# Expert stage without its second turn, and a wait of GpSimd for TensorE's product of a later group

## The chip, the cores and the metric

The kernel runs on one core of one Trainium2 chip. The time is device microseconds of one execution. Engines are named as in the profile: PE (TensorE), DVE (VectorE), ACT (ScalarE), POOL (GpSimd) and SP (SyncE, which issues most plain DMAs).

## The reference

The input is 128 images. A patch convolution turns each into 169 tokens of 128 numbers. Then four residual steps follow:

```python
h = tok_ref(x, ...)                                    # patch convolution: 128 x 169 x 128
h = h + attn0(layernorm(h), positions, values, ...)    # softmax over 256 neurons by distance
h = h + ffn0(layernorm(h), weight)                     # both operands scaled and rounded to fp8
h = h + attn1(layernorm(h))                            # softmax(h h^T / sqrt(512)) h, image by image
h = h + moe(layernorm(h), ...)                         # shared expert + 6 of 64 routed experts
```

The last step is the one that the change touches. `router_logits` pick six experts a token, with a gate each. An expert keeps the tokens that come first up to a capacity. For each expert:

```python
hg = einsum('ecd,efd->ecf', expert_in, w_gate)         # 128 -> 64
hu = einsum('ecd,efd->ecf', expert_in, w_up)           # 128 -> 64
expert_out = einsum('ecf,edf->ecd', silu(hg) * hu, w_down)   # 64 -> 128
sparse = segment_sum(gate * expert_out, token)         # back to the tokens
```

## The kernel before

All 21632 token rows are worked on in tiles of 128 rows; four tiles are a group (`TG`). A first part, to some 640 us, does the convolution and the neuron attention. Then comes `back`, in two stages.

**The braid** interleaves two kinds of work by a table of numbers: image pairs (kind 'b': fp8 product, self-attention; 64 steps) and router groups (kind 'r': norm, router, shared expert, the place of each row in its experts' lists; 43 groups, two in every three steps). `place_of(r, LATE)` gives the step in which router group r starts; LATE is 6. As soon as a router group's places are known, POOL sends each of its rows to six lists in memory (`scatter`, L1080: 1014 indirect DMAs `xed<-xr,idxs`). Ahead of the braid, DVE fills a few constant columns (L1685 to L1697), for which PE makes one small product (`first_rows`, L1326).

**The expert stage** goes through the lists in 1080 tiles, in 270 groups. `pipeline(engine, 0, NQ, parts)` makes each engine run a list of parts in every step; a part with lag n works on the group n steps back. The parts before are:

- SP: `load_rows` L1145, `xin<-xed`, four buffers.
- PE: `turn_e` (lag 0, four transposes into PSUM), `up` (lag 1, L1301: the rows stand, both weights wgu of the expert stream by; out is 128 rows x 128), `down` (lag 3, L1319), `turn_hh` (lag 2, L1310: four transposes of the activated 128x64 tiles).
- ACT: `copy_xe` (lag 0, L1459, `xeT`), `tanh_e` (lag 1, L1465), `copy_y` (lag 3, L1474: scales the four products by the gates into `yo`, four buffers, and so waits until the rows of the group four earlier have landed).
- DVE: `act_e` (lag 1, L1807 and L1811: the activation from tanh and the products), `copy_hT` (lag 2, L1816: the second turn, out of PSUM), `pick` (lag 0: gates and destinations).
- POOL: `spread` L1092, four indirect DMAs `ytk<-yo,idxy` a group, each to its token's place. After each DMA comes a small write (`pace`, L1098), and the next DMA waits for it.

From step 205 on (SUMS - 1), in every second step the final sums of a router group are woven in (`add_up`; SP loads them with `load_y`); the last of these are made after the last `spread`.

Semaphores count groups: `dn_done` rises by one with each group's `down`, `yo_r` with each `copy_y`, `xeT_r` with each `copy_xe`. `entries` (L917) reads the four experts' numbers of a group into registers of an engine (TENSOR_LOAD).

Of the kernel before, what the change touches and what calls it, by code (L numbers as in the profile page):

```python
# [27 lines left out]
TG = 4  # L28
# [869 lines left out]
def back(nc, io, sb0, sem, bank, wide, c, h1d, h3d, h4d, xed, ytk, out):  # L898
# [106 lines left out]
    the = sb("the", [128, 2, TG, F])  # L1005
    ae = sb("ae", [128, TG, F])
    hh = sb("hh", [128, 2, TG, F])
    hT = sb("hT", [F, 2, TG, 128])
# [9 lines left out]
    for name in ("s_wt", "s_ws", "s_zr", "s_c", "s_c2", "s_h1",  # L1018
                 "mrs_r", "xq_r", "q_r", "xqb_r", "qt_done", "xqT_r", "ffn_done", "h2_r", "bnc",
                 "mvc_r", "sdb_r", "rb_r", "xn_r", "xt_done2", "xnT_r", "s_done", "e_r", "pv_done", "rzb_r", "h3_r",  # L1020
                 "bnd", "mvd_r", "sdc_r", "rc_r", "x4_r", "x4t_done", "x4T_r", "lo_done", "gate_done", "up_done", "lo_r", "top_r",
                 "rep_r", "mask_r", "nl_r", "cum_done", "slot_r", "valid_r", "dest0_r", "dest_r", "taken_r",
                 "dk_r", "zk_r", "idx_r", "which_r", "goal_r", "token_r", "ex_r", "d6_r", "e6_r", "s6_r", "den_r", "rden_r", "row_r",
                 "th_r", "sa_r", "hs_r", "sh_done", "h4_r",
                 "first_v", "first_p", "early_v", "early_p", "late_v", "late_p", "tab_ready", "tail_z", "paced",
                 "xet_done", "xeT_r", "geu_done", "the_r", "ae_r", "hh_r", "ht_done", "hT_r", "dn_done", "match_r", "found_r", "gi_r", "idxy_r", "yo_r",
                 "add1_r", "add2_r", "add3_r", "ot_r"):
        n[name] = sem(name)
# [19 lines left out]
    LATE = 6  # L1048
    WHOLE = (0, place_of(GA, LATE) + 1, LATE)
# [4 lines left out]
    eH = (wide[0][:, 0:512], wide[0][:, 512:1024])  # L1054
    eO = (wide[1][:, 0:512], wide[1][:, 512:1024])
    SP, PE = mybir.EngineType.SP, mybir.EngineType.PE

    with nc.Block() as block:
        @block.gpsimd
        def _(p):  # L1060
# [26 lines left out]
            def spread(q, slot, rnd):  # L1087
                p.wait_ge(n["idxy_r"], q + 1)
# [15 lines left out]
        def _(sp):  # L1104
# [32 lines left out]
            braid(sp, 0, place_of(GR + 2, LATE - 1) + 1, LATE - 1,  # L1137
# [56 lines left out]
        def _(pe):  # L1194
# [110 lines left out]
            def turn_hh(q, slot, rnd):  # L1305
                pe.wait_ge(n["hh_r"], q + 1)
                after(pe, n["hT_r"], q - 1)
                pe.nop(nofuse=True)
                for j in range(TG):
                    last = pe.transpose(eH[slot % 2][0:F, j * 128:(j + 1) * 128], hh[:, slot % 2, j, :], ident[:, :])  # L1310
                last.then_inc(n["ht_done"], 1)

            def down(q, slot, rnd):
                experts = entries(PE, texp, TG * q, TG, NE - 1)
                pe.wait_ge(n["hT_r"], q + 1)
                after(pe, n["yo_r"], q - 1)
                pe.nop(nofuse=True)
                for j, e in enumerate(experts):
                    last = pe.matmul(eO[slot % 2][:, j * D:(j + 1) * D], hT[:, slot % 2, j, :],  # L1319
                                     wdt[:, bass.ds(e, 1), :].rearrange("p o f -> p (o f)"), start=True, stop=True)  # L1320
# [22 lines left out]
            def lists_late():  # L1343
# [9 lines left out]
                for part in range(3):  # L1353
# [4 lines left out]

            first_rows()
            braid(pe, *WHOLE, [('r', 1, halves(shared_up)), ('b', 0, turn_q), ('b', 0, ffn), ('b', 1, turn_x),  # L1360
                               ('b', 1, scores), ('r', 1, halves(count)), ('r', 1, halves(shared_down)), ('b', 1, mix),
                               ('r', 0, turn_r), ('r', 0, halves(route))], 0, GR)
# [4 lines left out]
            pipeline(pe, 0, NQ, [(0, turn_e), (1, up), (3, down), (2, turn_hh)], ES)  # L1367

        @block.scalar
        def _(a):  # L1370
# [90 lines left out]

            def tanh_e(q, slot, rnd):
                a.wait_ge(n["geu_done"], q + 1)
                after(a, n["ae_r"], q - 1)
                a.activation(the[:, slot % 2, :, :], eG[slot % 2][:, :].rearrange("p (j f) -> p j f", j=TG)[:, :, 0:F],  # L1465
                             ACT.Tanh, scale=0.5).then_inc(n["the_r"], 1)
# [11 lines left out]
            braid(a, *WHOLE, [('r', 1, halves(tanh)), ('b', 0, norm_q), ('b', 1, root_x), ('r', 0, root_r), ('b', 0, copy_q),  # L1478
                              ('b', 1, copy_x), ('r', 1, probs), ('b', 1, expo), ('r', 0, halves(copy_x4))], 0, GR)
            pipeline(a, 0, NQ, [(0, copy_xe), (1, tanh_e), (3, copy_y)], EI)  # L1480

        @block.vector
        def _(v):

            v.wait_ge(n["s_c"], 2)
# [199 lines left out]
            link(v.tensor_copy(col[:, 12:13], eiota[:, 0:1]))  # L1685
            link(v.tensor_scalar(col[0:C, 5:6], col[0:C, 12:13], float(CR), None, ALU.mult))
            link(v.memset(col[C:C + 1, 12:13], 0.0))
            link(v.memset(col[C:C + 1, 2:3], 128.0 * 16384))
            link(v.memset(col[C:C + 1, 18:19], 128.0 * 16384))
            link(v.memset(col[C:C + 1, 8:9], float(ZR)))  # L1690
            link(v.memset(col[C:C + 1, 4:5], float(ZR)))
            link(v.tensor_copy(token[:, :], tokeni[:, :]))
            link(v.tensor_copy(jk[:, :, :].rearrange("p j k -> p (j k)"), jki[:, :]))
            link(v.tensor_scalar(col[0:C, 10:11], col[0:C, 5:6], 1.0, None, ALU.add))
            v.tensor_scalar(diag[:, :], ident[0:C, 0:C], col[0:C, 10:11], None, ALU.mult).then_inc(n["first_v"], 1)
            v.wait_ge(n["first_p"], 1)
            link(v.tensor_copy(first1[:, :], rB[:, 0:NE]))  # L1697
# [124 lines left out]
            braid(v, 0, CUT, LATE, order, 0, GR)  # L1822
# [22 lines left out]
            hidden = [(1, act_e), (2, copy_hT), (0, pick)]  # L1845
            pipeline(v, 0, NQ, hidden, EI, end=SUMS - 1)
            weave(v, SUMS - 1, NQ + 2, NQ, hidden, EI, SUMS - 1, [(0, add_up)], NS)
# [59 lines left out]
```

## Time and profile before

| What | us |
| --- | --- |
| Median of 3 runs (2 others) | 3646.54 (3642.78, 3652.78) |
| Profiled execution: its own time | 3642.3 |
| Its span, first to last instruction | 3640.4 |
| Mean granted clock of TensorE | 0.73 of full speed |
| Busy: PE, DVE, POOL, ACT | 2589.7, 2243.0, 2755.5, 1602.7 |
| POOL, `scatter` x1014: busy, idle before | 999.5, 342.5 |
| POOL, `spread` x1080: busy, idle before | 1080.6, 226.5 |
| PE, `turn_hh` x1080: busy | 204.5 |
| DVE, `copy_hT` x270: busy | 182.6 |

The busy times are means over stages with different work, so they do not tell which engine sets the length of a stage. The idle time before a group of instructions, with what ended most of it, tells that better: an engine whose idle time always ends by an event of its own is not waiting for the others.

### The profile page before, as it was taken

The numbers are of one execution on the slowest core, as the hardware profiler recorded it, in microseconds if no ns is written. First come the engines' busy times: TensorE is split into PE (matmuls) and PEld (weight loads), VectorE is DVE, ScalarE is ACT, GpSimd is POOL, SyncE is SP. The second block draws the span as 40 slices with busy tenths as digits, with TensorE's granted clock in tenths as the row PEclk, the third lists the DMA queues.
The fourth block names the chain that finished last, engine by engine and source line by source line (L and its number), as shares of the span: only waits on it lengthen the run. The fifth ranks groups of instructions, "written<-read, shape, count | busy, mean of one in ns | idle before, by whom it ended". The sixth has DMA issues, their size and how long they took to land. (4 is left out here: it accounts for less than half of the span.)

```text
span 3640.4 us, 70351 instructions
## 1 busy us (share of the span) xinstructions
PE 2589.7 (71%) x13821; PEld 1909.1 (52%) x13822; DVE 2243.0 (62%) x7707; ACT 1602.7 (44%) x4281; POOL 2755.5 (76%) x4607
## 2 busy tenths in 40 slices
PE   5898887577777777777775458888776667777750
PEld 4777775244344344444443247766655556666640
DVE  6999998466667766767766434444444444566645
ACT  5888886344444444444443133333333333333330
POOL 5777773038888888888888888888888888888880
PEclk8999998555656655655555577777899998877775
DMA  8777773313232323222222253333333433599828
GB/s 304 242 233 249 240 241 110 98 49 94 91 94 90 93 86 96 79 88 74 81 74 72 64 151 110 110 109 110 109 109 108 112 101 105 183 277 274 237 77 288
DMA packets 452407, 501.73 MB, mean 138 GB/s; under 512 B 68935, under 2 KB 406017, under 8 KB 440786
## 3 DMA queue, kind: packets, MB, share of 16 engines
q1 hardware_dynamic: 368066, 366.96, 33.9%
q0 software_dynamic: 83232, 126.60, 10.4%
q10 hardware_dynamic: 944, 6.63, 0.6%
q14 instruction: 142, 1.16, 0.1%
q8 instruction: 23, 0.38, 0.0%
HBM read 257.02 MB, written 264.08 MB: 143 GB/s over the span
## 5 line engine op out<-in xcount | busy, mean ns | idle before, releaser
L1080 POOL DMA_INDIRECT xed<-xr,idxs x1014 | 999.5, 986 | 342.5 <-POOL pace L1085 177.7
L1092 POOL DMA_INDIRECT ytk<-yo,idxy x1080 | 1080.6, 1001 | 226.5 <-POOL pace L1098 204.8
L1474 ACT ACTIVATE yo<-wide,gi 128x128 f32<-128x128 f32 x1080 | 307.8, 368 | 908.9 <-DMA ytk<-yo,idxy 873.2
L1807 DVE SCALAR_TENSOR_TENSOR ae<-the,bank 128x256 f32<-128x256 f32 x270 | 113.5, 420 | 680.3 <-ACT the L1465 678.0
L1301 PE MATMUL bank<-wgu,xeT 128*128 x2160 | 378.5, 330 | 195.8 <-ACT xeT L1459 171.9
L1319 PE MATMUL wide<-wdt,hT 64*128 x2160 | 370.7, 321 | 143.5 <-DVE hT L1816 142.9
L1301 PEld LDWEIGHTS bank<-wgu,xeT 128*128 128x128 f32 x2160 | 333.5, 236 | 246.5 <-issue 246.1
L1319 PEld LDWEIGHTS wide<-wdt,hT 64*128 64x128 f32 x2160 | 312.1, 219 | 195.9 <-issue 193.2
L585 POOL TENSOR_TENSOR weff<-w,gam 128x384 f32<-128x384 f32 x338 | 305.2, 936 | 10.5 <-DMA tokb<-in_tokb 9.1
L1235 PE MATMUL wide<-xn,e 128*128 128x128 f32 (+3 forms) x1024 | 255.6, 370 | 35.0 <-ACT e L1391 35.0
L1291 PE MATMUL bank<-ident,xin 128*128 128x128 f32 x1080 | 201.7, 319 | 48.0 <-DMA xin<-xed 48.0
L1224 PE MATMUL bank<-xnT 128*128 128x169 f32 (+1 forms) x512 | 202.7, 524 | 42.0 <-ACT xnT L1381 42.0
L596 POOL TENSOR_TENSOR big<-big,scb 128x1024 f32<-128x1024 f32 (+1 forms) x43 | 103.9, 2416 | 162.6 <-ACT big L728 162.6
L1235 PEld LDWEIGHTS wide<-xn,e 128*128 128x128 f32 (+3 forms) x1024 | 146.9, 190 | 143.2 <-issue 76.4
L1310 PE MATMUL wide<-ident,hh 128*64 128x128 f32 x1080 | 204.5, 321 | 0.0
L617 PE MATMUL bank<-weff,xs 128*128 128x128 f32 x1690 | 199.0, 278 | 0.5 <-POOL weff L585 0.5
L617 PEld LDWEIGHTS bank<-weff,xs 128*128 128x128 f32 x1690 | 195.0, 194 | 2.1 <-issue 2.1
L1459 ACT ACTIVATE xeT<-bank 128x512 f32<-128x512 f32 x270 | 165.5, 613 | 68.9 <-PE bank L1291 67.9
L1816 DVE COPY hT<-wide 64x512 f32<-64x512 f32 x270 | 182.6, 676 | 17.1 <-PE wide L1310 16.7
L1291 PEld LDWEIGHTS bank<-ident,xin 128*128 128x128 f32 x1080 | 159.7, 168 | 53.2 <-issue 48.5
L1435 ACT ACTIVATE x4T<-wide 128x512 f32<-128x512 f32 (+1 forms) x43 | 25.4, 590 | 313.7 <-PE wide L1243 313.7
L1224 PEld LDWEIGHTS bank<-xnT 128*128 128x128 f32 (+1 forms) x512 | 90.1, 233 | 127.2 <-issue 110.6
(322 smaller groups left out, 5391.3 us busy)
## 6 DMA issues: line engine op xcount, KB each, us to landing
xin<-xed SPq DMA_DIRECT2D x1080, 74.0 KB
ytk<-zeros SPq DMA_DIRECT2D x42, 1536.0 KB, 9.6
yg<-ytk SPq DMA_DIRECT2D x42, 1536.0 KB
xs<-in_xcol SPq DMA_DIRECT2D x42, 1280.0 KB, 6.7
ytk<-yo,idxy POOLq DMA_INDIRECT x1080
xed<-xr,idxs POOLq DMA_INDIRECT x1014
H<-in_ximg SPq DMA_DIRECT2D x4, 2704.0 KB, 19.1
h1d<-H SPq DMA_DIRECT2D x42, 256.0 KB, 8.9
```

Of the source, the lines that this page charges most:

```text
L585: ins = p.tensor_tensor(weff[:, slot, j, k0:k1, :], w5[:, k0:k1, :], gam[:, bass.ds(TG * g + j, 1), k0:k1].rearrange("p o c -> p (o c)").u ...
L617: pe.matmul(psY[slot][:, j * D:(j + 1) * D], xs[:, slot, j, k, :], weff[:, slot, j, k, :], start=(j == 0 and k == 0), stop=False)
L1080: p.indirect_dma_start(xed[:, :], bass.IndirectOffsetOnAxis(ap=idxs[:, slot, j, k:k + 1], axis=0), xr[:, slot, j, :], None, bounds_check=Z ...
L1092: p.indirect_dma_start(ytk[:, :], bass.IndirectOffsetOnAxis(ap=idxy[:, slot, j:j + 1], axis=0), yo[:, slot % ES, j, :], None, bounds_check ...
L1224: last = pe.matmul(dst, xnT[:, i, 128 * h:128 * h + m], xnT[:, i, 0:T], start=True, stop=True)
L1235: last = pe.matmul(pP[0:m, 256 * i + D * h:256 * i + D * h + D], e[0:m2, i, 128 * h:128 * h + m], xn[0:m2, slot, 2 * i + h2_, :], start=(h ...
L1291: last = pe.transpose(eT_[slot % 2][:, j * 128:(j + 1) * 128], xin[:, slot, j, 0:D], ident[:, :])
L1301: last = pe.matmul(eG[slot % 2][:, j * 128:(j + 1) * 128], xeT[:, slot % 2, j, :], wgu[:, bass.ds(e, 1), :].rearrange("p o f -> p (o f)"), ...
L1310: last = pe.transpose(eH[slot % 2][0:F, j * 128:(j + 1) * 128], hh[:, slot % 2, j, :], ident[:, :])
L1319: last = pe.matmul(eO[slot % 2][:, j * D:(j + 1) * D], hT[:, slot % 2, j, :], wdt[:, bass.ds(e, 1), :].rearrange("p o f -> p (o f)"), star ...
L1474: last = a.activation(yo[:, slot % ES, j, :], eO[slot % 2][:, j * D:(j + 1) * D], ACT.Copy, scale=gi[:, slot, j, 0:1])
L1816: v.tensor_copy(hT[:, slot % 2, :, :].rearrange("p j d -> p (j d)"), eH[slot % 2][0:F, :])\
```

## The change

- **No second turn.** `up` exchanges its operands: the weights now stand and the turned rows stream by, so the product comes out as 128 features x 512 rows and needs no `turn_hh` and no `copy_hT`. `tanh_e` and `act_e` work on 64x512 instead of 128x256, and `act_e` writes `hT` itself. The weights that stand are copies: ACT's new `copy_w` (lag 0, last in its step) copies the four experts' wgu into `wst` (two buffers), after reading their numbers into registers. `down` and `copy_y` move from lag 3 to lag 2.
- **A wait on POOL.** `spread` of every even group q first waits until `down` of group q+3 is done (`dn_done` at q+4).
- **The braid.** LATE goes from 6 to 5 on PE, ACT and DVE; SP's braid stays at 5. DVE's constants and PE's `first_rows` move from ahead of the braid to behind its first three steps (`FILLED`). ACT waits for tables and weights ahead of the expert stage.

```diff
-    LATE = 6
-    WHOLE = (0, place_of(GA, LATE) + 1, LATE)
+    LATE = 5
+    FILLED = 3
+    WHOLE = (FILLED, place_of(GA, LATE) + 1, LATE)
...
             def spread(q, slot, rnd):
+                if slot % 2 == 0:
+                    p.wait_ge(n["dn_done"], min(q + 4, NQ) if isinstance(q, int) else q + 4)
                 p.wait_ge(n["idxy_r"], q + 1)
                 p.wait_ge(n["yo_r"], q + 1)
...
             def up(q, slot, rnd):
 
-                experts = entries(PE, texp, TG * q, TG, NE - 1)
+                pe.wait_ge(n["w_r"], q + 1)
                 pe.wait_ge(n["xeT_r"], q + 1)
                 after(pe, n["hh_r"], q - 1)
-                pe.nop(nofuse=True)
-                for j, e in enumerate(experts):
-                    last = pe.matmul(eG[slot % 2][:, j * 128:(j + 1) * 128], xeT[:, slot % 2, j, :],
-                                     wgu[:, bass.ds(e, 1), :].rearrange("p o f -> p (o f)"), start=True, stop=True)
+                for j in range(TG):
+                    last = pe.matmul(eG[slot % 2][:, j * 128:(j + 1) * 128], wst[:, slot % 2, j, :], xeT[:, slot % 2, j, :],
+                                     start=True, stop=True)
                 last.then_inc(n["geu_done"], 1)
...
+            braid(pe, 0, FILLED, LATE, parts, 0, GR)
             first_rows()
...
-            pipeline(pe, 0, NQ, [(0, turn_e), (1, up), (3, down), (2, turn_hh)], ES)
+            pipeline(pe, 0, NQ, [(0, turn_e), (1, up), (2, down)], ES)
...
+            def copy_w(q, slot, rnd):
+
+                experts = entries(AC, texp, TG * q, TG, NE - 1)
+                after(a, n["geu_done"], q - 1)
+                a.nop(nofuse=True)
+                for j, e in enumerate(experts):
+                    last = a.activation(wst[:, slot % 2, j, :], wgu[:, bass.ds(e, 1), :].rearrange("p o f -> p (o f)"),
+                                        ACT.Copy)
+                last.then_inc(n["w_r"], 1)
...
-            pipeline(a, 0, NQ, [(0, copy_xe), (1, tanh_e), (3, copy_y)], EI)
+            a.wait_ge(n["tab_ready"], 2)
+            a.wait_ge(n["s_wt"], 32)
+            pipeline(a, 0, NQ, [(0, copy_xe), (1, tanh_e), (2, copy_y), (0, copy_w)], EI)
...
-            hidden = [(1, act_e), (2, copy_hT), (0, pick)]
+            hidden = [(1, act_e), (0, pick)]
```

POOL at the head of the expert stage: the first two groups' DMAs (`ytk<-yo,idxy`), each followed by its pace write. Before:

```order
L1092 DMA ytk<-yo,idxy 129792x128 [waits idxy_r,yo_r]
L1098 MEMSET pace 128x1 [waits paced]
L1092 DMA ytk<-yo,idxy 129792x128
L1098 MEMSET pace 128x1 [waits paced]
L1092 DMA ytk<-yo,idxy 129792x128
L1098 MEMSET pace 128x1 [waits paced]
```

After:

```order
L1094 DMA ytk<-yo,idxy 129792x128 [waits yo_r,dn_done,idxy_r]
L1100 MEMSET pace 128x1 [waits paced]
L1094 DMA ytk<-yo,idxy 129792x128
L1100 MEMSET pace 128x1 [waits paced]
L1094 DMA ytk<-yo,idxy 129792x128
L1100 MEMSET pace 128x1 [waits paced]
L1094 DMA ytk<-yo,idxy 129792x128
L1100 MEMSET pace 128x1 [waits paced]
L1094 DMA ytk<-yo,idxy 129792x128 [waits idxy_r,yo_r]
```

The rows are the same; the first DMA of an even group has `dn_done` in its wait, that of an odd group has not.

ACT in the running expert stage, one step: `xeT` is copy_xe, `the` tanh_e, `yo` copy_y, `wst` copy_w. Before:

```order
L1459 ACTIVATE xeT<-bank0 128x512 [waits geu_done,xet_done]
L1465 ACTIVATE the<-bank3 128x256 [waits ae_r,geu_done]
L1474 ACTIVATE yo<-wide1,gi 128x128 [waits yo_out1,gi_r,dn_done]
L1474 ACTIVATE yo<-wide1,gi 128x128 x3
L1459 ACTIVATE xeT<-bank2 128x512 [waits geu_done,xet_done]
```

After:

```order
L1454 ACTIVATE xeT<-bank0 128x512 [waits geu_done,xet_done]
L1470 ACTIVATE the<-bank3 64x512 [waits ae_r,geu_done]
L1478 ACTIVATE yo<-wide1,gi 128x128 [waits yo_out2,gi_r,dn_done]
L1478 ACTIVATE yo<-wide1,gi 128x128 x3
L917 TENSOR_LOAD texp
L1463 ISA [waits geu_done]
L1463 ACTIVATE wst<-wgu 128x128
L1463 ISA
L1463 ACTIVATE wst<-wgu 128x128
L1463 ISA
L1463 ACTIVATE wst<-wgu 128x128
L1463 ISA
```

The copies of the weights stand behind the `yo` copies of their step, and these wait for `yo_out`, the landing of an earlier group's rows.

PE in one step of the running expert stage: `bank<-ident,xin` is turn_e, `bank<-wgu,xeT` or `bank<-xeT,wst` up, `wide0<-ident,hh` turn_hh, `wide1<-wdt,hT` down. Before:

```order
L1291 MATMUL bank2<-ident,xin 128x128 [waits xeT_r,xin_in3]
L1291 MATMUL bank2<-ident,xin 128x128 x3
L917 TENSOR_LOAD texp
L1301 ISA [waits xeT_r,hh_r]
L1301 MATMUL bank1<-wgu,xeT 128x128
...
L1319 ISA [waits hT_r]
L1319 MATMUL wide1<-wdt,hT 128x128
...
L1310 MATMUL wide0<-ident,hh 64x128 [waits hh_r]
L1310 MATMUL wide0<-ident,hh 64x128 x3
```

After:

```order
L1293 MATMUL bank0<-ident,xin 128x128 [waits xeT_r,xin_in0]
L1293 MATMUL bank0<-ident,xin 128x128 x3
L1302 MATMUL bank3<-xeT,wst 128x128 [waits hh_r,xeT_r,w_r]
L1302 MATMUL bank3<-xeT,wst 128x128 x3
L917 TENSOR_LOAD texp
L1312 ISA [waits hh_r,yo_r]
L1312 MATMUL wide1<-wdt,hT 128x128
```

`up` has lost its reads of the experts' numbers and has gained the wait for `w_r`; `down` stands behind it and `turn_hh` is gone.

## Rows read from the trace of the kernel before

**Rows 1.** Busy time by stretch: us, then per engine (instructions), clock, DMA, GB/s.

```profile
785.70:2126.80 1341.10, 930.93 (x3759) 533.67 (x3759) 891.28 (x3869) 531.00 (x1594) 1132.18 (x2029) 0.59 0.29 86
2126.80:3163.60 1036.80, 767.02 (x4783) 651.85 (x4784) 430.14 (x1393) 379.21 (x1194) 869.60 (x1601) 0.85 0.41 114
3163.60:3556.10 392.50, 278.98 (x1548) 242.80 (x1546) 242.68 (x566) 125.91 (x395) 333.39 (x559) 0.72 0.73 216
```

**Rows 2.** Waits of POOL, 2126 to 3556 us: total, times, longest.

```profile
POOL ytk L1092 <- POOL pace L1098: 204.8, 1068, 0.8
POOL ytk L1092 <- DVE idxy L1800: 0.2, 1, 0.2
```

**Rows 3.** POOL's expert DMAs, to 3163.6 us and after: busy, mean ns, idle.

```profile
L1092 POOL DMA_INDIRECT ytk<-yo,idxy x801 | 779.8, 974 | 167.4 <-POOL pace L1098 152.3 <-issue 14.9 <-POOL pace L1085 0.2
...
L1092 POOL DMA_INDIRECT ytk<-yo,idxy x280 | 301.7, 1078 | 59.3 <-POOL pace L1098 52.7 <-issue 6.4 <-DVE idxy L1800 0.2
```

**Rows 4.** Lines of POOL and ACT from 2000 to 2604.1 us, for their counts.

```profile
L1092 POOL DMA_INDIRECT ytk<-yo,idxy x369 | 358.6, 972 | 77.1 <-POOL pace L1098 70.5 <-issue 6.4 <-POOL pace L1085 0.2
...
L1474 ACT ACTIVATE yo<-wide,gi 128x128 f32<-128x128 f32 x380 | 108.3, 368 | 308.0 <-DMA ytk<-yo,idxy 285.9 <-PE wide L1319 22.1
```

**Rows 5.** Timeline of POOL: start, duration, instruction, [idle before <-releaser].

```profile
2601.77 0.97 POOL L1092 DMA_INDIRECT ytk<-yo,idxy  x1 [0.19 <-POOL pace L1098]
2603.05 0.97 POOL L1092 DMA_INDIRECT ytk<-yo,idxy  x1 [0.19 <-POOL pace L1098]
```

**Rows 6.** Timeline of ACT, then of PE, after group 91's rows.

```profile
2604.13 1.14 ACT L1474 ACTIVATE yo<-wide,gi 128x128 f32<-128x128 f32 x4 [3.20 <-DMA ytk<-yo,idxy]
2605.14 0.61 ACT L1459 ACTIVATE xeT<-bank 128x512 f32<-128x512 f32 x1
...
2606.10 1.15 PE L1301 MATMUL bank<-wgu,xeT 128*128 x8 [1.27 <-ACT xeT L1459]
```

**Rows 7.** Lines of ACT by shape over the whole span: busy, mean ns, idle.

```profile
L1459 ACT ACTIVATE xeT<-bank 128x512 f32<-128x512 f32 x270 | 165.5, 613 | 68.9 <-PE bank L1291 67.9 <-issue 1.0
...
L451 ACT ACTIVATE post<-post 128x256 f32<-128x256 f32 x1 | 0.4, 416 | 0.0
```

**Rows 8.** Timeline of ACT: the four xq copies of the braid's first step.

```profile
653.06 1.65 ACT L1403 ACTIVATE xq<-h1s,mrs 128x128 f32<-128x128 f32 x4
```

**Rows 9.** Timeline: PE and ACT at 2094 us, then at 2146 us.

```profile
2094.31 1.06 PE L1301 MATMUL bank<-wgu,xeT 128*128 x8
...
2095.29 1.16 PE L1319 MATMUL wide<-wdt,hT 64*128 x8
...
2096.49 1.14 ACT L1474 ACTIVATE yo<-wide,gi 128x128 f32<-128x128 f32 x4 [0.70 <-PE wide L1319]
...
2146.03 1.11 PE L1291 MATMUL bank<-ident,xin 128*128 128x128 f32 x4 [40.11 <-DMA xin<-xed]
2146.93 2.00 PE L1301 MATMUL bank<-wgu,xeT 128*128 x8
...
2150.97 1.14 ACT L1474 ACTIVATE yo<-wide,gi 128x128 f32<-128x128 f32 x4 [1.62 <-PE wide L1319]
```

**Rows 10.** Timeline in the woven part: POOL's last row of group 212, ACT's copy.

```profile
3235.92 1.88 POOL L1092 DMA_INDIRECT ytk<-yo,idxy  x1 [0.19 <-POOL pace L1098]
...
3241.36 1.14 ACT L1474 ACTIVATE yo<-wide,gi 128x128 f32<-128x128 f32 x4 [1.29 <-DMA ytk<-yo,idxy]
```

**Rows 11.** Timeline of DVE, and PE's L1235, early in the braid.

```profile
684.98 0.75 DVE L1523 SCALAR_TENSOR_TENSOR h<-bank,fscale,h1s 128x512 f32<-128x512 f32 x1
...
692.48 0.43 DVE L1507 TENSOR_SCALAR xq<-xq 128x512 f32<-128x512 f32 x1 [5.36 <-ACT xq L1403]
...
695.20 0.17 DVE L1501 RECIPROCAL rb<-sdb 128x4 f32<-128x4 f32 x1
...
705.90 0.43 DVE L1507 TENSOR_SCALAR xq<-xq 128x512 f32<-128x512 f32 x1 [5.87 <-ACT xq L1403]
...
L1235 PE MATMUL wide<-xn,e x16: 414/428/579, 690.6 to 695.5; 128*128 128x128 f32 x4, 41*128 41x128 f32 x4, 128*41 128x128 f32 x4, 41*41 41x128 f32 x4
```

More of the change, by code:

```diff
@@ L1004, in back @@
     xeT = sb("xeT", [128, 2, TG, 128])
[L1005 to L1008, printed above, removed]
+    the = sb("the", [F, 2, TG * 128])
+    wst = sb("wst", [128, 2, TG, 2 * F])
+    ae = sb("ae", [F, TG * 128])
+    hT = sb("hT", [F, 2, TG * 128])
     yo = sb("yo", [128, ES, TG, D])
@@ L1053, in back @@
     eG = (bank[1], bank[3])
-    eH = (wide[0][:, 0:512], wide[0][:, 512:1024])
     eO = (wide[1][:, 0:512], wide[1][:, 512:1024])
-    SP, PE = mybir.EngineType.SP, mybir.EngineType.PE
+    SP, PE, AC = mybir.EngineType.SP, mybir.EngineType.PE, mybir.EngineType.Activation
     with nc.Block() as block:
@@ L1135, in store_h4 @@
                              h4[:, slot, 0:nj, :]).then_inc(h4_out[slot], 16)
-            braid(sp, 0, place_of(GR + 2, LATE - 1) + 1, LATE - 1,
+            braid(sp, 0, place_of(GR + 2, LATE) + 1, LATE,
                   [('b', 0, load_h1), ('b', 3, store_h3), ('r', 3, halves(store_h4)), ('r', 0, load_h3)], 0, GR)
@@ L1294, in up @@
             def up(q, slot, rnd):
-                experts = entries(PE, texp, TG * q, TG, NE - 1)
+                pe.wait_ge(n["w_r"], q + 1)
                 pe.wait_ge(n["xeT_r"], q + 1)
                 after(pe, n["hh_r"], q - 1)
-                pe.nop(nofuse=True)
-                for j, e in enumerate(experts):
-                    last = pe.matmul(eG[slot % 2][:, j * 128:(j + 1) * 128], xeT[:, slot % 2, j, :],
-                                     wgu[:, bass.ds(e, 1), :].rearrange("p o f -> p (o f)"), start=True, stop=True)
+                for j in range(TG):
+                    last = pe.matmul(eG[slot % 2][:, j * 128:(j + 1) * 128], wst[:, slot % 2, j, :], xeT[:, slot % 2, j, :],
+                                     start=True, stop=True)
                 last.then_inc(n["geu_done"], 1)
[L1305 to L1311, printed above, removed]
             def down(q, slot, rnd):
                 experts = entries(PE, texp, TG * q, TG, NE - 1)
-                pe.wait_ge(n["hT_r"], q + 1)
+                pe.wait_ge(n["hh_r"], q + 1)
                 after(pe, n["yo_r"], q - 1)
@@ L1464, in tanh_e @@
                 after(a, n["ae_r"], q - 1)
-                a.activation(the[:, slot % 2, :, :], eG[slot % 2][:, :].rearrange("p (j f) -> p j f", j=TG)[:, :, 0:F],
-                             ACT.Tanh, scale=0.5).then_inc(n["the_r"], 1)
+                a.activation(the[:, slot % 2, :], eG[slot % 2][0:F, :], ACT.Tanh, scale=0.5).then_inc(n["the_r"], 1)
             def copy_y(q, slot, rnd):
@@ L1684, in _, with constants @@
             C = NE
[L1685 to L1697, printed above, removed]
+            def constants():
+                v.wait_ge(n["s_c"], 2)
+                link(v.tensor_copy(col[:, 12:13], eiota[:, 0:1]))
+                link(v.tensor_scalar(col[0:C, 5:6], col[0:C, 12:13], float(CR), None, ALU.mult))
+                link(v.memset(col[C:C + 1, 12:13], 0.0))
+                link(v.memset(col[C:C + 1, 2:3], 128.0 * 16384))
+                link(v.memset(col[C:C + 1, 18:19], 128.0 * 16384))
+                link(v.memset(col[C:C + 1, 8:9], float(ZR)))
+                link(v.memset(col[C:C + 1, 4:5], float(ZR)))
+                link(v.tensor_copy(token[:, :], tokeni[:, :]))
+                link(v.tensor_copy(jk[:, :, :].rearrange("p j k -> p (j k)"), jki[:, :]))
+                link(v.tensor_scalar(col[0:C, 10:11], col[0:C, 5:6], 1.0, None, ALU.add))
+                v.tensor_scalar(diag[:, :], ident[0:C, 0:C], col[0:C, 10:11], None, ALU.mult).then_inc(n["first_v"], 1)
+                v.wait_ge(n["first_p"], 1)
+                link(v.tensor_copy(first1[:, :], rB[:, 0:NE]))
             def rows_of(width, start, end, base, pad):
@@ L1821, in _ @@
                      ('r', 1, place), ('r', 1, denominator), ('r', 0, norm), ('r', 1, shared_out)]
-            braid(v, 0, CUT, LATE, order, 0, GR)
+            braid(v, 0, FILLED, LATE, order, 0, GR)
+            constants()
+            braid(v, FILLED, CUT, LATE, order, 0, GR)
             v.wait_ge(n["taken_r"], C1)
```

28 lines of the change are left out of this document (11 added, 17 removed).

## The prediction

> **What bounds the kernel now.** I read the busy shares by stage first [rows 1]. The columns to watch are POOL's and TensorE's clock: from 785.7 us to 3556.1 us POOL (GpSimd) issues indirect DMAs, 1132, 870 and 333 us of busy time in the three stretches, while PE, at 931, 767 and 279, is below it in each. That alone does not make POOL the bound; its waits do. In the expert stage, 2126 to 3556 us, POOL waits 204.8 us for its own pace write and 0.2 us for another engine [rows 2]. So whatever PE, DVE and ACT do there is hidden, and the stage's length is POOL's pitch: 800 rows in the first 1036.8 us (the row x801 has the next group's first), 280 rows in the last 392.5 us, where the sums are woven in [rows 1, 3]. Four rows make a group: 1036.8/200 = 5.18 us, so 10.37 us a pair of groups, and 2 x 392.5/70 = 11.21 us a pair in the woven part.
>
> It follows at once that taking 1080 transposes from PE and 270 copies from DVE shortens nothing by itself. The question is whether the new wait ever becomes what POOL waits for.
>
> **The added wait.** Write S(q) for the start of group q's four rows on POOL. For even q, S(q+2) now needs down(q+5). I follow back what down(q+5) needs. In PE's new order it stands behind up(q+6). That needs the copied weights of group q+6, and on ACT copy_w(q+6) stands behind copy_y(q+4). And copy_y(q+4) needs the yo buffer that group q was sent from (four buffers), that is, S(q)'s rows landed. So S(q) to S(q+2) is a closed chain, and I add it up:
>
> 1. S(q) to copy_y(q+4). By 2604.1 us POOL had issued 369 rows and ACT 380 copies [rows 4], so the copy that starts at 2604.13 is group 95's, released by the landing of group 91's last row, issued at 2601.77 [rows 5, 6]: 2.36 us after that row's start. Three row pitches of 1.28 us (2601.77 to 2603.05) stand ahead: 3.83 + 2.36 = 6.19 us.
> 2. copy_y's four copies: 2604.13 to 2605.14 = 1.01 us [rows 6].
> 3. copy_w: four 128x128 copies from SBUF to SBUF, not in the trace. The nearest rows: the 128x256 copy takes 416 ns, and the 128x512 one from PSUM 613 [rows 7]; copy_y's 128x128 with one pointer 368 [rows 4]. A 128-wide one without pointer is an estimate of 0.31 us (416 less half the step from 256 to 512 columns), and the four copies of copy_y start some 0.25 us apart (1.01/4), so 3 x 0.25 + 0.31 = 1.06 us. I take 1.05. Ends: 0.91 (starts 0.2 us apart) and 1.65, what the four xq of 128x128 with two pointers take [rows 8]. The read of the expert's number into a register I cost at nothing: PE does it between its own blocks, and at the high clock up and down follow each other with no gap [rows 9].
> 4. Handover to PE: xeT ends 2605.75 and up starts 2606.10, 0.35 us [rows 6] (lower end 0.04, if issue overlaps).
> 5. up(q+6) and down(q+5) until the next engine acts on it: 2094.31 to 2096.49 = 2.18 us where the clock is high, 2146.93 to 2150.97 = 4.04 us where it is low [rows 9].
> 6. POOL's own start: 0.2 us [rows 5].
>
> Sum: 10.98 us a pair at the high clock, 12.84 at the low one, against 10.37 now. Behind the waiting DMA on POOL stand all later rows, and behind these, ACT's copies and the sums: nothing hides it. At either clock level POOL now idles, 0.61 or 2.47 us a pair. Before, down(q+3) was no part of POOL's path.
>
> **Which clock.** Over the stretches the granted clock was 0.59, 0.85 and 0.72 of full speed [rows 1], that is, shares of the low level (0.5) of 0.82, 0.30 and 0.56. The level moves within the kernel of before: at 2094 us, where block follows block, it is high, and at 2146 us, on the first work after 40 us of idle PE, low [rows 9]. After the change PE has three blocks a group instead of four and a longer pause in each pair, as POOL makes it wait; that is nearer to the scatter stretch, where PE also pauses between blocks of other work, than to the calm expert stretch. I therefore take the low level's share from the scatter stretch, 0.82. The ends are 0.30 (as before) and 1. Calm part: 0.82 x 2.47 + 0.18 x 0.61 = 2.14 us a pair, times 100 pairs = +214 us.
>
> The Trainium skill, "TensorE: Matmul & The Clock Gate", Part 4 on the transpose, has a rule against this choice: a transpose in PE's transpose mode doesn't count as PE being busy in the same way. By it, taking the transposes away lowers no clock. No row of this case separates the two; the time by the rule is rival A's.
>
> **The woven part**, 35 pairs. The row pitch is 1.40 us (392.5/280), so step 1 is longer by 3 x 0.12: 13.21 and 11.35, against 11.21: +2.00 and +0.14. Landing is slower too: group 212's last row (counted likewise) starts at 3235.92 and the copy it releases at 3241.36 [rows 10], 5.44 us instead of 2.36. Between 0 and 3.1 us more I take 1.5, as a slower POOL thins the traffic. So 0.82 x 3.5 + 0.18 x 1.64 = 3.17 us a pair, x 35 = +111 us.
>
> **The start.** LATE 5 brings the router groups, and with them POOL's first row, one plain step earlier: 705.90 - 692.48 = 13.42 us [rows 11]. Against it, DVE's constants now stand between attn_out(0), ahead of 684.98, and ffn_out(2), and their last copy waits for first_rows, which on PE stands behind mix(1), ended about 695.5 + 0.4 = 695.9. With 0.7 us for the products and 0.4 for handing and the copy, DVE is free at 697.0. Then ffn_out and statistics (2.1 us) and the five operations of quant (692.48 to 695.20, 2.7 us) end at 701.8 where they ended at 695.2: 6.6 us late. Net -13.4 + 6.6 = -7 us; ends -13.4 (step 3 catches up) and 0. POOL is the bound of the braid as well, so what it gains at the start it keeps. SP keeps its own lag, 5.
>
> **The rest.** The wider tanh and products on DVE (64x512 instead of 128x256), the idle time on PE and DVE, and ACT's wait for the tables lie beside POOL's rows and off the chain above; if that cover were gone, they would add some 0.2 us a pair. The last sums are as before.
>
> **The sum.** Against the profiled execution's 3642.3 us (4 us under the median of the runs): +214 + 111 - 7 = +318, so 3960 us.
>
> By the Trainium skill, "ScalarE: Activation LUTs", "What ACT_TABLE_LOAD costs", an activation without pointer operands takes 186 ns plus 0.833 ns a column, and neighbours overlap by 93 ns; an estimate from it is 0.89 us for copy_w. It would take 0.16 x 135 = 22 us off. At 512 columns it gives 613 ns, which is the row of xeT [rows 7].
>
> **Rivals.**
> A. The clock stays as before (shares 0.30 and 0.56). Then 100 x (0.30 x 2.47 + 0.70 x 0.61) = +117 and 35 x (0.56 x 3.5 + 0.44 x 1.64) = +94, less 7: 3846 us. For it: the products of a group are the same as before; against it: PE pauses longer in each group.
> B. The other side: POOL never waits, as copy_w, up and down fit into the pair. The point from which it decides is 10.37 us a pair: the chain must fall from 10.98 to under it, which needs the high clock throughout, copy_w and the handover at their lower ends (0.14 + 0.31 = 0.45) and a landing faster by 0.2. Then the start alone is left: 3635 us, or 3629 if it keeps the whole step. For it: the high clock held over long pieces of the calm stage; against it: three terms at their ends at once.
> C. copy_w costs what xq costs, 1.65 us [rows 8], because each copy is issued at its own expert's address: 0.6 x 135 = +81 on the main sum, 4041 us. For it: a register is set before each copy; against it: PE reads at such addresses without a gap.
> D. The wait is weaker than I read it, since the count of down products is ahead of POOL anyway. In the kernel of before that held, with four buffers of lead; the chain says that it can't once POOL starts only on down(q+5). It would end as B.
>
> **Chances.** Main 0.60 (own range 3870 to 4060: the low level throughout and the full landing give 247 + 179 - 7 = +419, copy_w and the handover at their lower ends -60), A 0.20, C 0.12, B and D 0.08, half of it at 3629, half at 3635 (0.04 each). Range 3770 to 4060: it leaves out B, part of A and the upper end of C. A measurement of this kernel tells 0.3%, 11 us, from no change: faster 0.04, same 0.04, slower 0.92.
>
> **What would show it.** POOL's waits in the expert stage should have a new line, its DMA waiting for PE's down, once every two groups, about 2 us each, 300 us in all; none on odd groups. The calm part should last about 1250 us for the first 200 groups, the granted clock there should fall towards 0.6, and copy_w should take about 1.05 us ahead of up. POOL's first scatter should stand about 7 us earlier. I am wrong if POOL still waits only for its pace, or if the wait is there and copy_w or the clock is of another size.

## The result and the profile after

The changed kernel takes 4128.79 us (median of 8 runs, 4119.74 to 4133.29), the kernel before 3646.61 us (8 runs): a ratio of 1.132, 95% interval 1.130 to 1.133. That is 482 us slower. I had forecast 3960 us with a range up to 4060: the direction and the place were right, the size was not.

The profiled execution took 4127.85 us, its span 4126.0 us against 3640.4. The busy time by stretch, cut at the same events as in [rows 1] (POOL's first expert row, the first row of group 200, POOL's last row); columns are stretch, length, busy time of PE, PEld, DVE, ACT, POOL with instructions, granted clock, DMA share, GB/s:

```profile
785.70:2130.50 1344.80, 944.70 (x3763) 539.38 (x3763) 897.37 (x3886) 541.30 (x1633) 1134.39 (x2029) 0.58 0.29 86
2130.50:3476.10 1345.60, 1018.95 (x3980) 850.56 (x3980) 413.83 (x1198) 601.04 (x1994) 869.80 (x1600) 0.50 0.32 88
3476.10:4042.50 566.40, 333.06 (x1301) 278.18 (x1300) 238.67 (x502) 196.89 (x654) 337.06 (x560) 0.50 0.51 150
```

POOL's busy time in the two expert stretches is that of before within 4 us; the calm one is 1345.6 - 1036.8 = 308.8 us longer, the woven one 566.4 - 392.5 = 173.9. POOL's first expert row comes 3.7 us later. That is the whole difference. And the clock column reads 0.50, the low level throughout, where before it read 0.85 and 0.72.

POOL's waits from 2130 to 3476 us, and then from 3476 to 4042 us (total, times, longest), against [rows 2]:

```profile
POOL ytk L1094 <- DVE idxy L1807: 322.4, 99, 8.9
POOL ytk L1094 <- POOL pace L1100: 133.2, 693, 0.8
...
POOL ytk L1094 <- DVE idxy L1807: 181.5, 33, 6.5
POOL ytk L1094 <- POOL pace L1100: 46.6, 244, 0.2
```

The new wait is there, once a pair, as forecast, though longer: 504 us in all where I expected 300. But its name is unexpected: not PE's down, but DVE's idxy. Which of the two it is must be read from the timeline. One pair of the calm part, POOL's first and last row of group q, then ACT, PE and POOL again (start, duration, instruction):

```profile
2602.68 0.97 POOL L1094 DMA_INDIRECT ytk<-yo,idxy  x1 [3.11 <-DVE idxy L1807]
2606.51 0.97 POOL L1094 DMA_INDIRECT ytk<-yo,idxy  x1 [0.19 <-POOL pace L1100]
...
2608.86 1.14 ACT L1478 ACTIVATE yo<-wide,gi 128x128 f32<-128x128 f32 x4 [2.32 <-DMA ytk<-yo,idxy]
2609.88 0.92 ACT L1463 ACTIVATE wst<-wgu 128x128 f32 x4
...
2610.85 2.07 PE L1302 MATMUL bank<-xeT,wst 128*128 128x128 f32 x8 [1.89 <-ACT wst L1463]
2612.85 2.07 PE L1312 MATMUL wide<-wdt,hT 64*128 x8
...
2614.96 1.14 ACT L1478 ACTIVATE yo<-wide,gi 128x128 f32<-128x128 f32 x4 [1.41 <-PE wide L1312]
...
2615.88 0.97 POOL L1094 DMA_INDIRECT ytk<-yo,idxy  x1 [3.18 <-DVE idxy L1807]
```

Read from the top: the last row lands and releases copy_y 2.35 us after its start, copy_w follows on it, up waits for wst, down follows up, and when down is over (2614.96, where ACT takes its product) POOL needs another 0.92 us to its next row. The sum is 6.18 + 1.02 + 0.97 + 4.11 + 0.92 = 13.20 us a pair, against 10.37 before. The mean is 13.46, as some pairs are longer.

### The profile page after: what moved, and what is told of

It reads as the page before. It is cut to its first block and busy times, and to the rows that moved or that the text cites. A ratio compares the mean times of both kernels' runs of the same rounds, so it can differ in the third digit from the quotient of the medians.

```text
span 4126.0 us, 68898 instructions
## 1 busy us (share of the span) xinstructions
PE 2892.2 (70%) x12741; PEld 2137.8 (52%) x12742; DVE 2224.5 (54%) x7437; ACT 1899.2 (46%) x5360; POOL 2761.7 (67%) x4607
## 5 line engine op out<-in xcount | busy, mean ns | idle before, releaser
L1302 PE MATMUL bank<-xeT,wst 128*128 128x128 f32 x2160 | 557.9, 440 | 541.5 <-ACT wst L1463 541.5
L1814 DVE SCALAR_TENSOR_TENSOR ae<-the,bank 64x512 f32<-64x512 f32 x270 | 183.5, 680 | 1199.6 <-ACT the L1470 1199.6
L1302 PEld LDWEIGHTS bank<-xeT,wst 128*128 128x128 f32 x2160 | 479.3, 327 | 648.4 <-ACT wst L1463 554.8
L1478 ACT ACTIVATE yo<-wide,gi 128x128 f32<-128x128 f32 x1080 | 308.8, 368 | 652.9 <-DMA ytk<-yo,idxy 462.3
L1312 PE MATMUL wide<-wdt,hT 64*128 x2160 | 558.2, 437 | 0.3 <-DVE hT L1818 0.3
L1312 PEld LDWEIGHTS wide<-wdt,hT 64*128 64x128 f32 x2160 | 478.9, 324 | 60.8 <-issue 60.5
L1470 ACT ACTIVATE the<-bank 64x512 f32<-64x512 f32 x270 | 159.8, 592 | 457.7 <-PE bank L1302 457.0
L1293 PE MATMUL bank<-ident,xin 128*128 128x128 f32 x1080 | 300.3, 432 | 16.8 <-DMA xin<-xed 16.8
L1463 ACT ACTIVATE wst<-wgu 128x128 f32 x1080 | 248.5, 323 | 0.1
L1293 PEld LDWEIGHTS bank<-ident,xin 128*128 128x128 f32 x1080 | 192.7, 216 | 78.5 <-issue 76.6
L1818 DVE TENSOR_TENSOR hT<-ae,bank 64x512 f32<-64x512 f32 x270 | 186.4, 691 | 11.9
```

What stands on the lines that cost most here:

```text
L1293: last = pe.transpose(eT_[slot % 2][:, j * 128:(j + 1) * 128], xin[:, slot, j, 0:D], ident[:, :])
L1302: last = pe.matmul(eG[slot % 2][:, j * 128:(j + 1) * 128], wst[:, slot % 2, j, :], xeT[:, slot % 2, j, :], start=True, stop=True)
L1463: last = a.activation(wst[:, slot % 2, j, :], wgu[:, bass.ds(e, 1), :].rearrange("p o f -> p (o f)"), ACT.Copy)
L1478: last = a.activation(yo[:, slot % ES, j, :], eO[slot % 2][:, j * D:(j + 1) * D], ACT.Copy, scale=gi[:, slot, j, 0:1])
L1818: v.tensor_tensor(hT[:, half, :], ae[:, :], eG[half][F:2 * F, :], ALU.mult).then_inc(n["hh_r"], 1)
```

## The experiments

Times stand against runs of the kernel before on the same chip (3642 to 3649 us).

**1. Without the wait.**

```diff
-                if slot % 2 == 0:
-                    p.wait_ge(n["dn_done"], min(q + 4, NQ) if isinstance(q, int) else q + 4)
```

> The changed kernel without the wait of GpSimd for down; all else is kept. Theory 1 (the wait closes a chain from POOL's rows over landing, copy_y, copy_w, up and down back to POOL, 13.2 us a pair of groups): the chain is open, POOL goes back to its own pitch of 10.4 us a pair, about 3645 us. Theory 2 (ACT and PE alone form a loop: copy_w, up, down, copy_y, next copy_w, 4.1 + 1.0 + 1.0 = 6.1 us a group at the low clock level): then POOL waits for yo instead, 12.2 us a pair, about +1.8 x 135 = 245 us, near 3890 us, unless the clock rises, when the loop is 4.2 us and hidden. The clock of the calm stretch decides between them: 0.5 gives 3890, 0.9 gives 3645.

Measured: 3871.55 us, ratio 1.061 (1.059 to 1.062). So the wait is worth 257 us of the 482, and 225 us remain without it: the second theory held, at a granted clock of 0.50 in the calm part. ACT and PE in that kernel:

```profile
2606.01 1.15 ACT L1476 ACTIVATE yo<-wide,gi 128x128 f32<-128x128 f32 x4 [1.50 <-PE wide L1310]
2607.03 0.92 ACT L1461 ACTIVATE wst<-wgu 128x128 f32 x4
...
2608.00 2.07 PE L1300 MATMUL bank<-xeT,wst 128*128 128x128 f32 x8 [1.07 <-ACT wst L1461]
2610.00 2.07 PE L1310 MATMUL wide<-wdt,hT 64*128 x8
...
2612.11 1.14 ACT L1476 ACTIVATE yo<-wide,gi 128x128 f32<-128x128 f32 x4 [1.41 <-PE wide L1310]
```

copy_y waits for down, copy_w stands behind copy_y, up waits for copy_w, and the next down stands behind up: a loop of 6.10 us a group, 12.2 a pair, in which POOL has no part. POOL, at 5.18 us a group before, now waits for yo (the profile calls its wait "issue", 281 us). This loop is a second limit that the change made, hidden behind the first. At the high clock it would be hidden: with 2.18 us for up and down [rows 9] it comes to an estimated 4.2 us a group.

**2. The wait alone, in the kernel before.**

```diff
             def spread(q, slot, rnd):
+                if slot % 2 == 0:
+                    p.wait_ge(n["dn_done"], min(q + 4, NQ) if isinstance(q, int) else q + 4)
```

> The kernel before plus the wait of GpSimd alone (even groups wait for down of the group three on). Theory 1 (the wait costs only because copy_w stands behind copy_y and ahead of up): in the order of before, down of group q+5 needs the landing of group q-1 and not of q, about 10 us of chain in 15.5 us of time, so POOL never waits: 3647 us, within 0.3%. Rival (any wait of POOL for a product that comes late costs, whatever ACT does): POOL starts 0.95 us after its release in every pair, +0.75 x 135 = 100 us or more, 3750 us or above.

Measured: 3685.44 us, ratio 1.010 (1.008 to 1.011). Not within 0.3%, but far from the rival:

```profile
POOL ytk L1094 <- PE wide L1321: 39.4, 13, 12.1
```

13 waits of 135 pairs: one of 12.1 us at the head of the stage, 12 in the woven part, none in the calm one. There the theory holds: in the order of before down is early enough. So the wait and copy_w's place make the loss together; the wait alone is worth some 36 us. The granted clock of the calm part is 0.92 here, in the order of before, and 0.50 in the first run, in the new order; POOL is held by down in the calm part of neither.

**3. The wait kept, copy_w moved ahead of tanh and copy_y.**

```diff
-            pipeline(a, 0, NQ, [(0, copy_xe), (1, tanh_e), (2, copy_y), (0, copy_w)], EI)
+            pipeline(a, 0, NQ, [(0, copy_xe), (0, copy_w), (1, tanh_e), (2, copy_y)], EI)
```

> The changed kernel with the wait, and with copy_w moved from the last place of ACT's step to the place behind copy_xe, ahead of tanh and copy_y. Theory 1: up of group q+6 no longer stands behind copy_y of group q+4, so the chain starts from the landing one group earlier: 6.2 + 1.0 + 0.5 + 0.9 + 4.1 + 0.95 = 13.7 us in the 15.5 us that three groups take; POOL is the bound again, 10.4 us a pair, 3640 to 3670 us at either clock level. Rival (ACT's copies and the low clock bound, wherever copy_w stands): PE has 5.2 us a group at the low level and ACT's step is as long as now: the gain is at most copy_w's 0.97 us a pair, 130 us, so about 4000 us.

Measured: 3670.57 us, ratio 1.005 (1.003 to 1.007), as the first theory has it. One entry's place in a list gives back some 460 of the 482 us, at a granted clock of only 0.65 in the calm stretch. It opens both loops, as up no longer stands behind copy_y.

**4. The same, and without the wait.** (The edits of 1 and 3.)

> The changed kernel with copy_w behind copy_xe and without the wait of POOL. If neither copy_w's place nor the loop of ACT and PE is left in POOL's way, POOL has its own pitch throughout and the time is that of before or a few us under it, 3640 to 3650 us. With the wait (the run before this) POOL waited 12 times, 25 us in all, at the head and in the woven part; the theory that these waits are all that was left of the loss expects 25 us less than 3671, 3646 us; the rival (the loss of 21 us comes from the low clock, not the wait) expects 3670 us again.

Measured: 3633.27 us, ratio 0.998 (0.996 to 0.999): some 0.2% under the kernel before. POOL in the expert stage waits for its pace alone again:

```profile
POOL ytk L1092 <- POOL pace L1098: 200.3, 1055, 0.3
POOL ytk L1092 <- issue: 19.8, 10, 2.1
```

The loss of the third run was thus the wait's, and the clock (0.66 here in the calm part) costs nothing where PE is not in the path.

**5. Eight yo buffers in the changed kernel.** With them the landing of S(q) leaves the chain.

```diff
-    yo = sb("yo", [128, ES, TG, D])
+    yo = sb("yo", [128, EI, TG, D])
...
-                if not isinstance(q, int) or q >= ES:
-                    a.wait_ge(yo_out[slot % ES], 16 * TG * (2 * rnd + slot // ES))
+                if not isinstance(q, int) or q >= EI:
+                    a.wait_ge(yo_out[slot], 16 * TG * rnd)
```

> The changed kernel with eight yo buffers instead of four: copy_y waits for the landing of the group eight earlier. Theory 1: the landing of S(q) drops out of the chain to S(q+2), and what is left is the loop of ACT and PE at the low clock level, as without the wait: 12.2 us a pair calm and woven alike, about 3870 us. Rival (the wait costs by itself, because POOL starts late after each release, and the landing is beside it): 13.2 us a pair or little less, 4050 to 4130 us.

Measured: 3872.86 us, ratio 1.063, the time of the first run to 2 us, with POOL's wait still in place. What the wait costs is therefore the landing that it ties to up and down; without the landing in it, the loop of ACT and PE is what is left.

**6. The sums one group later.**

```diff
-SUMS = QS + 10
+SUMS = QS + 11
```

> The changed kernel with the sums woven in from one group later on, so that their loads fall to the odd groups. Theory (the woven pair is 16.4 to 17.4 us because each load of a sum meets the rows of the even group, whose landing is in the chain: 6.6 us after the last row instead of 2.4): with the load beside the odd group's rows, whose landing is not in the chain, the woven pair falls towards the calm 13.4, 3 to 4 us x 33 = 100 to 130 us less, about 4010 us. Rival (the transfers slow landing of all rows alike): no change, 4110 to 4130 us.

Measured: 4068.75 us, ratio 1.116; 60 us less than the changed kernel, about half of what the theory expected. In the changed kernel, the load of a sum (SP) falls on the first rows of an even group:

```profile
3649.23 0.97 POOL L1094 DMA_INDIRECT ytk<-yo,idxy  x1 [6.46 <-DVE idxy L1807]
3653.06 0.97 POOL L1094 DMA_INDIRECT ytk<-yo,idxy  x1 [0.19 <-POOL pace L1100]
...
3659.67 1.14 ACT L1478 ACTIVATE yo<-wide,gi 128x128 f32<-128x128 f32 x4 [6.66 <-DMA ytk<-yo,idxy]
3660.69 0.92 ACT L1463 ACTIVATE wst<-wgu 128x128 f32 x4
...
3661.66 2.07 PE L1302 MATMUL bank<-xeT,wst 128*128 128x128 f32 x8 [6.23 <-ACT wst L1463]
...
3665.78 1.14 ACT L1478 ACTIVATE yo<-wide,gi 128x128 f32<-128x128 f32 x4 [1.41 <-PE wide L1312]
...
3650.98 0.33 SPq L1152 DMA_DIRECT2D yg<-ytk  x1
...
3666.68 0.97 POOL L1094 DMA_INDIRECT ytk<-yo,idxy  x1 [6.14 <-DVE idxy L1807]
```

The last row of the group (3653.06) lands after 6.61 us instead of 2.35, and the pair takes 17.45 us. The same trace shows that the load makes the landing long. 28 of the 35 woven pairs have a load beside their even group's rows, and there the landing takes 5.0 to 6.7 us. The last of these loads is issued at 3942.65; behind it the even groups land in 2.2 us again, as in this pair of 13.04 us (first and last row, the copy released, the next pair's first row):

```profile
3971.09 0.97 POOL L1094 DMA_INDIRECT ytk<-yo,idxy  x1 [1.78 <-DVE idxy L1807]
...
3974.91 0.97 POOL L1094 DMA_INDIRECT ytk<-yo,idxy  x1 [0.19 <-POOL pace L1100]
...
3977.12 1.14 ACT L1478 ACTIVATE yo<-wide,gi 128x128 f32<-128x128 f32 x4 [1.91 <-DMA ytk<-yo,idxy]
...
3984.13 0.97 POOL L1094 DMA_INDIRECT ytk<-yo,idxy  x1 [3.02 <-DVE idxy L1807]
```

With the loads moved, the woven part is about 50 us shorter. Where a copy still waits for an even group's landing, that takes 2.1 to 2.7 us, but in most even groups the last row now starts 5.3 us behind the first instead of 3.83, as one row takes 2.5 us on POOL instead of 0.97. So the loads still cost, at another place of the chain.

**7. pick ahead of act_e on DVE.**

```diff
-            hidden = [(1, act_e), (0, pick)]
+            hidden = [(0, pick), (1, act_e)]
```

> The changed kernel with pick ahead of act_e in DVE's step. The profile of the changed kernel names DVE's idxy as what ends POOL's waits. Theory (that is only the last event of a semaphore before POOL's start; POOL is released by down and takes 0.95 us to start): idxy is written over 2 us earlier in each step, POOL still starts 0.95 us after the end of down, the pair stays 13.2 us, the time 4115 to 4140 us, and the name in the profile changes to PE's product. Rival (POOL does wait for idxy): its rows come up to 0.9 us earlier a pair, 120 us less, about 4010 us.

Measured: 4058.12 us, ratio 1.113, between the two. Its trace splits the answer:

```profile
2618.82 0.97 POOL L1094 DMA_INDIRECT ytk<-yo,idxy  x1 [3.13 <-PE wide L1312]
...
2617.91 1.15 ACT L1478 ACTIVATE yo<-wide,gi 128x128 f32<-128x128 f32 x4 [1.41 <-PE wide L1312]
...
2618.84 0.18 DVE L1807 TENSOR_SCALAR idxy<-gi 128x4 int32<-128x4 f32 x1
```

Here the idxy of that moment is written after POOL's row has begun, and POOL still starts 0.91 us after the end of down; the profile now names PE. So idxy was the name of a coincidence. The calm part is nearly as long as in the changed kernel (1341 us); 57 of the 70 us came from the woven part (509 us instead of 566). The sums' loads are now issued 0.3 to 4.9 us ahead of the even group's first row instead of 1.6 to 2.1 us behind it, and the landings of the even groups that ACT waits for have a median of 3.9 us instead of 6.3. That the loads moved because an earlier pick frees the row buffers earlier is not shown. I had not foreseen this, and the expected places of idxy ("over 2 us earlier in each step") were wrong too: pick runs straight behind act_e of the step before, where it stood.

**8. Four transposes for PE to do, read by nobody.** PE gets back the four passes a group that the second turn had.

```diff
                 last.then_inc(n["dn_done"], 1)
+                for j in range(TG):
+                    pe.transpose(wide[0][:, j * 128:(j + 1) * 128], ident[:, :], ident[:, :])
```

> The changed kernel with four transposes of the identity behind each down, written to PSUM and read by nobody: as many as the second turn had. PE idles 3 us a pair, they take 2.1 at the low clock level. Theory A (PE needs that work for the high clock): the granted clock of the calm stretch goes from 0.50 towards 0.85, up and down take 2.2 instead of 4.1 us, the pair 11.3 us, 135 x 1.9 = 255 us less, about 3870 us. Theory B (transposes don't hold the clock, or pauses in the chain end it anyway): clock 0.50, pair 13.2 to 13.6 us, 4130 to 4180 us.

**9. Two products instead of the four transposes.**

```diff
+                for j in range(2):
+                    pe.matmul(wide[0][:, j * 128:(j + 1) * 128], ident[:, :], ident[:, :], start=True, stop=True)
```

> The changed kernel with two products of the identity by itself behind each down, instead of the four transposes of the run before: the same four passes and the same time on PE, in products rather than transposes. If the clock counts a product and not a transpose, the granted clock of the calm stretch rises from 0.57 with transposes towards 0.8 or more, the pair falls under 12 us and the time under 3950 us. If the two are alike to it, the clock stays near 0.57 and the time near 4099 us.

**10. Eight transposes.**

```diff
-                for j in range(TG):
+                for j in range(2 * TG):
                     pe.transpose(wide[0][:, j * 128:(j + 1) * 128], ident[:, :], ident[:, :])
```

> The changed kernel with eight transposes of the identity behind each down instead of four, read by nobody. At the low level PE's work then is 14.5 us a pair (turn_e 1.1, up 2.0, down 2.0, dummies 2.1 a group, twice), more than the chain's 13.2, so PE has no pause left at that level. Theory A (the level fell because the chain leaves PE pauses): the clock of the calm stretch rises to 0.8 or more, up and down take 2.2 us, the pair 11.3 to 11.7, about 3900 us. Theory B (the level has nothing to do with PE's pauses): the clock stays near 0.5, PE's 14.5 us set the pair, 4270 to 4300 us.

Measured: 4099.07 us (ratio 1.124), 4101.17 us (1.125) and 4026.96 us (1.104). Busy times and clock (the number before the last two) from 2150 to 3400 us, in that order:

```profile
2150.00:3400.00 1250.00, 1064.31 (x4585) 917.43 (x4586) 394.42 (x1146) 580.25 (x1903) 823.74 (x1520) 0.57 0.32 86
...
2150.00:3400.00 1250.00, 1062.66 (x4605) 918.31 (x4605) 395.80 (x1148) 586.03 (x1912) 830.01 (x1530) 0.59 0.31 87
...
2150.00:3400.00 1250.00, 953.10 (x5576) 855.82 (x5576) 419.81 (x1199) 607.20 (x1982) 863.75 (x1587) 0.79 0.34 94
```

Transposes and products give the same clock and time within 2 us. Eight transposes whose result nobody reads make the kernel 102 us faster, since TensorE is then at the high level for some 0.58 of the calm stretch, (0.79 - 0.5)/0.5. Neither theory had its number: A expected 3900 us, but the clock was 0.79 and not high throughout, and the woven part (landing) took no less time.

**11. The fourth kernel with the start of before** (constants and `first_rows` ahead of the braid).

```diff
-    LATE = 5
-    FILLED = 3
-    WHOLE = (FILLED, place_of(GA, LATE) + 1, LATE)
+    LATE = 6
+    WHOLE = (0, place_of(GA, LATE) + 1, LATE)
```

> The kernel with copy_w behind copy_xe and without the wait, which took 3633 us, with the start of the kernel before: LATE 6, constants and first_rows ahead of the braid. Theory (what that kernel gains is the start's 6 to 7 us): 3640 us, the time of before. Rival (the gain comes from the shorter work of PE and DVE in the expert stage): 3633 us again.

**12. The new start alone, in the kernel before:** the edit of 11 the other way round, with the constants and `first_rows` behind three steps.

> The kernel before with only the change of the braid's start: LATE 5 and the constants with first_rows behind three steps. The step of the prediction: POOL's first scatter comes 6 to 7 us earlier after the braid's start and POOL keeps that to the end, 3640 us, a ratio of 0.998. Rival: the braid falls behind POOL later on, so the gain is given back by the end of the scatter stretch: 3646 us, a ratio of 1.000.

Measured: 3642.97 us, ratio 0.999 (0.998 to 1.000), and 3644.28 us, ratio 0.999 (0.998 to 1.000). Both are compatible with 6 us and with nothing, so the gain of the fourth kernel can't be divided between the start and the shorter expert work by time. The trace shows the start's part: from ACT's first instruction of the braid to POOL's first scatter, before and then in the changed kernel:

```profile
652.82 0.21 ACT L1398 ACTIVATE mrs<-mur 128x8 f32<-128x8 f32 x1 [21.99 <-POOL iiota L1069]
...
785.67 1.31 POOL L1080 DMA_INDIRECT xed<-xr,idxs  x1 [133.83 <-issue]
...
659.85 0.21 ACT L1393 ACTIVATE mrs<-mur 128x8 f32<-128x8 f32 x1 [21.89 <-POOL iiota L1069]
...
786.65 1.31 POOL L1080 DMA_INDIRECT xed<-xr,idxs  x1 [127.45 <-issue]
```

132.85 us before, 126.80 after: 6.05 us less; in the twelfth run 126.30, 6.55 less. In the changed kernel's profiled execution the braid began 7 us late, so the 6 us don't show in its span. That is not the change's doing: in the first and the fifth run, with the same code up to there, it began at 651.57 and 651.99 us.

## Why the prediction was right and wrong

- **The bound, and nothing from the removed work: right.** POOL's busy time stayed, its waits made the difference, and taking out the transposes and copies shortened nothing that the runs can tell (fourth and eleventh run, 0.998 and 0.999).
- **The closed chain S(q), landing, copy_y, copy_w, up, down, S(q+2): it held** (the pair in the timeline; fifth run: without the landing the wait costs nothing more; third run: with copy_w ahead of copy_y little).
- **Three steps of the sum had the right size in the calm part:** step 1 with the landing 6.18 us for 6.19, step 2 1.02 for 1.01, step 5 at the low clock 4.11 for 4.04.
- **Step 3, copy_w: 0.92 us for 1.05, at the lower end;** rival C's 1.65 did not occur. The Trainium skill's "ScalarE: Activation LUTs", "What ACT_TABLE_LOAD costs", gave 0.89 as an estimate, and the 0.92 of the trace is close to it. **Step 4, the handover: 0.05 for 0.35.** Together 0.43 us a pair too dear, some 43 us of the calm part.
- **Step 6, POOL's start: wrong, 0.92 us for 0.2.** The 0.19 us that I took [rows 5] is the idle time behind POOL's own pace write; behind a release by PE POOL takes longer (the seventh run shows 0.91 too). Why it does, no run shows. It makes 0.72 x 100 = 72 us of the calm part.
- **The clock: wrong.** I took a share of the low level of 0.82; it was 1.0: 0.18 x 1.86 x 100 = 33 us of the calm part. Rival A, the clock as before, was the wrong way round. My reason, that PE pauses longer because POOL makes it wait, failed too: without the wait the calm part is at 0.50 all the same (first run). The rule cited for it, that a transpose doesn't count as PE's work in the same way (the Trainium skill, "TensorE: Matmul & The Clock Gate", Part 4), is not borne out for the fp32 transposes here: four of them and two products gave 0.57 and 0.59, and eight transposes 0.79.
- **So the calm part:** 12.51 us forecast, + 0.33 (clock) + 0.72 (POOL's start) - 0.43 (copy_w, handover) + 0.07 (up and down) = 13.20, the pair of the timeline. The mean of 13.46 has a few longer pairs in it.
- **The woven part: the term of the landing was mis-sized.** I took half of the 3.1 us in [rows 10], arguing that a slower POOL thins the traffic. It didn't. In the kernel before, the loads already fell beside the even groups, and POOL waited for none of these landings; over the groups 200 to 254 the ones that ACT waits for have a median of 6.0 us, more than the 5.44 of the one group that I read. Group 234 there (POOL's first and last row, the copy released 6.12 us after it, the load):

```profile
3356.88 0.97 POOL L1092 DMA_INDIRECT ytk<-yo,idxy  x1 [0.19 <-POOL pace L1098]
...
3360.71 1.83 POOL L1092 DMA_INDIRECT ytk<-yo,idxy  x1 [0.19 <-POOL pace L1098]
...
3366.83 1.14 ACT L1474 ACTIVATE yo<-wide,gi 128x128 f32<-128x128 f32 x4 [6.56 <-DMA ytk<-yo,idxy]
...
3357.04 0.33 SPq L1150 DMA_DIRECT2D yg<-ytk  x1
```

In the changed kernel the median is 6.3 us. So the landing hardly changed, but the new wait put it into POOL's chain. I had forecast 14.38 us a pair (11.21 + 3.17). The pair in the sixth experiment differs by + 2.75 (landing, 6.61 for 3.86), + 0.70 (POOL's start), + 0.41 (up and down, the clock above all), - 0.43 (copy_w, handover) and - 0.36 (rows, 3.83 for 4.19: the slower rows fell in the odd groups), and that is its 17.45. The 28 pairs with a load took 17.21 us in the mean, the other 7 only 12.06: 79 us more and 16 us less than forecast, together the 174 - 111 = 63 us that the woven part is over.

- **The start: right as a step (6.05 us for 7), invisible in the span,** where it met a late start of the braid and a scatter stretch 2.7 us longer.
- **The range:** its lower end of 3870 does not follow from the terms named beside it, 318 - 60 gives 3900.
- **Not in the prediction: the loop of ACT and PE alone.** With it I would have seen that the change costs some 225 us even without the wait, and that the place of copy_w, not the wait, is the common cause.
- **Rivals B and D:** neither occurred. D would have been right for the order of before (second run, calm part).

Open: why the order of before holds 0.85 of full speed on average in the calm part and the changed one 0.50. POOL's wait is not needed for it (0.50 without it in the first run), and the four passes taken away are not the reason by themselves, as giving PE four transposes a group brought only 0.57.

## What to carry to other kernels

A wait on an engine that is the bound costs nothing only if the event it waits for doesn't depend on that engine's own recent work; so follow it back through each engine's program order until it reaches the waiting engine or leaves the window, and then look for shorter loops beside the one found. A copy that feeds the next group does not belong behind one that waits for the last group. And where the profile names the releaser of a wait on several semaphores, compare the end of the named instruction with that of the others before believing it.

## What the runs showed of the hardware that I had not expected

- GpSimd's indirect DMA starts 0.91 to 0.92 us after ScalarE takes the product of TensorE that releases both, against 0.19 us of idle time behind GpSimd's own write.
- Extra TensorE work with no use, eight transposes a group, took 102 us off the time by the clock (0.79 instead of 0.50 in the calm stretch); the same four passes as transposes or as products gave the same clock within 0.02.
- The landing of a group's last row took 5.0 to 6.7 us after the row's start where a sum's load was issued 1.6 to 2.1 us into the group, and 2.2 us in the five even groups behind the last such load.
